# Placing the normalisation of the first two attention blocks, in three parts, later in the order of events

## The diff under test

In the order of events, a block's normalisation may not begin before a given half stage: 22 for the first block, 28 for the second; the third's place (50) stays. For the first two blocks the normalisation is no longer one event on VectorE: the event N issues the first transpose, ND the reciprocal and the multiply, and a new event NF the last transpose. O comes three places after N and not two. What follows in the list (OD, the rounds of the layer norm, FT, FH, FG) follows later too. The operations are the same.

```diff
         NORM_ROUNDS, NORM_PACE = 5, 4
+        IN_PARTS = (0, 1)
+        NORMALISE_FROM = (22, 28, len(HALVES) + 2)
         ROUTE_ROUNDS = 4
...
                     if w != LAST_BLOCK:
-                        first = max(k + 1, len(HALVES) + 2) if w == LAST_BLOCK - 1 else k + 1
-                        small.extend((first + 2 * m, step, w) for m, step in enumerate(("N", "O")))
+                        first = max(k + 1, NORMALISE_FROM[w])
+                        steps = ((0, "N"), (2, "NF"), (3, "O")) if w in IN_PARTS else ((0, "N"), (2, "O"))
+                        small.extend((first + m, step, w) for m, step in steps)
...
-                late = (reads[reads_late[0]], reads_late[1]) if reads_late else None
+                late = (reads[reads_late[0]], reads_late[1]) if reads_late and reads_late[0] in reads else None
...
+        in_parts = {}
+
         def dve_event(dve, kind, i):
...
+            elif kind == "N" and i in IN_PARTS:
+                in_parts[i] = normalise(dve, i)
+                advance(in_parts[i], 1)
+            elif kind == "ND" and i in IN_PARTS:
+                advance(in_parts[i], 2)
+            elif kind == "NF":
+                finish(in_parts[i])
             elif kind == "ND":
                 finish(normalise(dve, i))
```

## The program it belongs to

```python
x = x + 0.5 * ffn(layernorm(x))      # 8 experts, top 2, 128 -> 512 -> 128
# attention, 16 heads of 8
scores = einsum('bhqd,bhkd->bhqk', q, k) * rel_emb[clip(|i - j|, 0, 16)]
attn = softmax(where(causal, -inf, scores) / sqrt(8))
ctx = einsum('bhqk,bhkd->bhqd', attn, v)
x = x + (ctx @ Wo + bo)
x = x + 0.5 * ffn(layernorm(x))
```

## Where the time went without the edit

| | before |
|---|---|
| median of 3 runs | 277.64 us (276.64 to 278.85) |
| the profiled execution | 276.54 us, span 274.8 us on its slowest core |
| granted TensorE clock | 0.994 to 1.0 on all cores |
| TensorE busy | 252.7 us (92%) |
| VectorE busy | 228.3 us (83%) |
| ScalarE busy | 200.0 us (73%) |
| GpSimd busy | 83.7 us (30%) |
| chain that ended last | PE 50%, DVE 26%, ACT 9%, issue 6% |
| readings of the scores' bands (L1403) | first at 131.8 us, last at 209.5 us |

### One profiled run, no edit

One profiled execution on the slowest core, in us unless ns is written; L12 is line 12 of the kernel. 1 busy time (PEld: TensorE's weight loads), 2 busy tenths in 40 slices (PEclk: granted clock), 3 DMA queues, 4 the chain that ended last, 5 costly groups with the idle time before them and its releaser, 6 DMA issues.

```text
span 274.8 us, 7747 instructions; the slowest of 8 cores (272.9 to 274.8 us)
## 1 busy us (share of the span) xinstructions
PE 252.7 (92%) x3014; PEld 190.1 (69%) x3040; DVE 228.3 (83%) x676; ACT 200.0 (73%) x376; POOL 83.7 (30%) x105
## 2 busy tenths in 40 slices
PE   8899899999999999997899798969999999999994
PEld 4576677776577766763567575746777769987893
DVE  3476999998789999998967879898778658877974
ACT  2378999887999889958486446445667788976980
POOL 6153003000014006435999624333346002200000
PEclk9999999999999999999999999999999999999999
DMA  7995000000000000000000000000000000000000
GB/s 142 242 342 178 4 1 2 2 0 2 1 2 0 4 2 0 4 0 2 0 4 2 1 2 4 0 2 2 1 2 2 2 4 2 0 4 19 2 2 19
DMA packets 3219, 6.94 MB, mean 25 GB/s; under 512 B 240, under 2 KB 1904, under 8 KB 3184
## 3 DMA queue, kind: packets, MB, share of 16 engines
q1 hardware_dynamic: 3184, 6.45, 8.3%
HBM read 6.19 MB, written 0.26 MB: 23 GB/s over the span
## 4 chain that ended last, share of the span: by engine, by line
PE 50%; DVE 26%; ACT 9%; issue 6%; DMA 5%; SPq 4%; DVEq 0%; ACTq 0%
DVE mid_lo L723 7%; PE PS L1288 7%; DMA stage_km<-w 5%; PE PS L1270 5%; PE PS L506 4%; PE PS L490 4%; PE PS L508 4%; PE PS L509 4%; ACT shared L616 4%; PE PS L491 4%; PE PS L489 3%; PE PS L1273 3%; DVE X L733 3%; PE PS L1234 3%; DVE shared L1403 2%
## 5 line engine op out<-in xcount | busy, mean ns | idle before, releaser
L616 ACT ACTIVATE shared<-PS,par 128x512 f32<-128x512 f32 (+1 forms) x128 | 73.0, 599 | 7.1 <-PE PS L491 4.9
L723 DVE TENSOR_TENSOR mid_lo<-shared,mid_hi 128x512 bf16<-128x512 f32 (+1 forms) x96 | 69.6, 732 | 9.9 <-ACT mid_hi L623 4.5
L1316 ACT ACTIVATE PT<-PS 128x512 f32<-128x512 f32 x80 | 45.1, 596 | 31.5 <-PE PS L1273 18.9
L506 PE MATMUL PS<-weights,mid_hi 128*128 128x128 bf16 x384 | 66.0, 219 | 0.8 <-DVE X L733 0.8
L508 PE MATMUL PS<-weights,mid_hi 128*128 128x128 bf16 x384 | 65.9, 219 | 0.0
L509 PE MATMUL PS<-weights,mid_lo 128*128 128x128 bf16 x384 | 65.9, 219 | 0.0
L619 ACT ACTIVATE mid_hi<-PS,par 128x512 bf16<-128x512 f32 x64 | 47.1, 736 | 0.0
L490 PE MATMUL PS<-t_lo,weights 128*128 128x512 bf16 (+1 forms) x128 | 41.7, 326 | 1.1 <-issue 0.5
L491 PE MATMUL PS<-t_hi,weights 128*128 128x512 bf16 (+1 forms) x128 | 41.7, 326 | 0.0
L489 PE MATMUL PS<-t_hi,weights 128*128 128x256 bf16 (+1 forms) x115 | 36.9, 321 | 3.8 <-ACT shared L616 1.9
L506 PEld LDWEIGHTS PS<-weights,mid_hi 128*128 128x128 bf16 x384 | 37.6, 98 | 3.1 <-DVE X L733 1.0
(11 more groups left out here) (169 smaller groups left out, 464.1 us busy)
## 6 DMA issues: line engine op xcount, KB each, us to landing
stage_km<-w SPq DMA_DIRECT2D x8, 512.0 KB, 12.7
par<-p SPq DMA_DIRECT2D x1, 904.5 KB, 13.1
X<-x SPq DMA_DIRECT2D x2, 256.0 KB, 7.5
c<-k SPq DMA_DIRECT2D x1, 297.0 KB, 3.2
out<-X SPq DMA_DIRECT2D x2, 128.0 KB, 2.0
par<-p SPq DMA_DIRECT2D x1, 236.5 KB, 5.5
```

The lines of the kernel that those rows point to most:

```text
L506: pe.matmul(o, m_h, w2_hi[:, e, ht, :], start=(ht == 0 and t == 0), stop=False, skip_group_check=True)
L616: act.activation(units_of(n, c, q, ht, ht + 1)[:, 0, :], bank[ht][:, 0:width], ACT.Relu, bias=b1[:, HT * e + ht:HT * e + ht + 1]).then_inc ...
L723: dve.tensor_tensor(lo, units, hi, ALU.subtract).then_inc(f["lo_dve"], 1)
L1316: act.activation(PT[:, i % RING, :, :], bank[4 + i % 2].rearrange("p (j q) -> p j q", j=4), ACT.Exp).then_inc(a["exp_done"], 1)
```

## Measured

Change in run time: +0.38%.

The changed kernel takes 278.23 us (median of 21 runs) against 277.42 us (median of 21 runs): a ratio of 1.0038, 95% interval 1.0025 to 1.0052. It is slower by about 0.4%: 0.8 us by the medians, 1 us by the ratio, where 1.6 us less had been forecast. In some executions the cores of one die run at a much lower clock and the time is 17 to 31 us longer; ratios, intervals and counts of core spans leave these executions out.

The account below looks back on a forecast made before the run. TensorE and VectorE were taken to share the limit during attention. The terms, 1.7 - 0.3 + 0.4 + 1.5 - 1.7, gave 1.6 us saved, so 276.0 us, with a range of 273.6 to 278.3 us.

Parts of the forecast that it names:

- The first normalisation's idle time goes: First block's normalisation: two transposes and a multiply, 2.7 us, held readings up; TensorE's 1.66 us wait should go, about 1.7 us gained.
- 0.3 us lost at half stages 19 to 21: Half stages 19 to 21: no units are ready, so VectorE was expected to bind and 0.3 us be lost again.
- 0.4 us gained around 22 to 25: Half stages 22 to 25: first block's three parts replace the second block's whole normalisation; perhaps 0.4 us gained.
- 1.5 us from where the layer norm had stood: Layer norm's old place, costing TensorE 1.90 us: second block's parts, about 2 us, replace it; 1.5 us expected back.
- The layer norm in its late place costs 1.7 us: Half stage 34 onwards: nearly 5 us of steps exceed VectorE's 1.44 us free of 8; 1.7 us new TensorE idle time.
- The strongest slower way: Held layer norm steps and reading of blocks three and four starve TensorE by 4 us, gains smaller: 278.8 us; no separate chance.

## Review

### Why the prediction was wrong

The forecast was 276.0 us: 3.3 us gained on the way to the layer norm, 1.7 us lost in it. The changed kernel took 278.23 us against 277.42 (ratio 1.0038), because its late layer norm runs into an addition on GpSimd; with no round of the layer norm at the one half stage (37) where it does, and nothing else edited, it took 273.93 us, 1.5% faster than before.

| layer norm | normalisations as before | normalisations as changed |
|---|---|---|
| at its old place | 277.42 us (ratio 1) | not possible, it follows the second block |
| old place, collision avoided | 0.9940 | |
| late place, five rounds in a row | 1.0066 | 1.0038 (the change) |
| late place, collision avoided | 0.9897 | 0.9853 |

- **The first normalisation's idle time goes, 1.7 us: right.** TensorE's 1.66 us of idle time is gone, and the reading of half stage 16 begins 1.7 us earlier. Its cause was only half seen: the 0.99 us multiply in that normalisation was itself held by a GpSimd addition. It ends at 156.28 us, the addition (from 154.24 us) at 156.13 us, and free it takes 0.29 us. With the normalisation late but whole, and no addition beside it, TensorE did not stand idle behind it at all.
- **0.3 us lost at half stages 19 to 21, 0.4 us gained around 22 to 25, 1.5 us from where the layer norm had stood: right in the sum.** The four terms gave 3.3 us. At half stage 32 the changed kernel was 4.7 us ahead with one projection of 1.16 us still owed: 3.5 us. The single sizes were less good, and that they cancel is partly luck: with the owed projection taken off where there was one, the lead was 1.7 us at half stage 16, 0.9 us at 22, 2.2 us at 28 and 3.5 us at 32, so 0.8 us lost, then 1.3 us and 1.3 us gained.
- **The layer norm in its late place costs 1.7 us because nearly 5 us of steps don't fit: this step failed.** At full clock it cost all 3.5 us, of which 2.08, 0.32 and 0.65 us are seen as TensorE idle time. And the reason was wrong. The forecast compared VectorE's free time in a window with the length of the steps, and counted a held 1.78 us step as if it were work: without the hold the steps add up to 3.1 us. The work does fit: with no round at half stage 37 the same steps in the same stretch left none of the 2.08 us, 3.2 of the 3.5 us came back (half stage 47 was read at 65.7 and not at 68.9 us), and the late place was no worse than the old one (ratio 0.9897 against 0.9940, layer norm moved alone, both without the collision). What costs is one step that reads two operands from SBUF and is issued just behind a stage's maximum, while GpSimd makes its 1.89 us addition: it waited to the addition's end, 1.78 us in place of 0.16, and the next reading and TensorE waited with it. The same happened to the step that makes the low half of the next layer's input, 1.61 us in place of 0.42, which the move had put behind a later stage's maximum.
- **TensorE's clock: missing from the sum.** Behind the 2.08 us of idle time the granted clock fell on seven of eight cores, to 0.59 in the mean of one 4 us window. A fallen core took 275.12 us and one at full clock 273.81 us. Eight extra matmuls in that idle time kept the clock on all eight cores of the profiled execution and took the ratio from 1.0038 to 0.9989. The kernel before loses clock as well, at its own 1.90 us of idle time: 59 of 104 core spans that were taken beside the runs with extra matmuls were below 0.998, at 274.91 us for those at 0.994 against 273.88 at full clock. By these spans cores at full clock show no difference between the kernels (273.81 and 273.88 us), and the measured 1 us would be what the clock adds at the slowest of eight cores: falls that are somewhat more frequent (97 of 152 core spans), dearer, and more often double (below 0.99 in 16 of 152 against 6 of 104). This last split is not shown. The two sets of spans were not taken together, another set of the kernel before has 273.56 us at full clock, and the first fall of each double one in the profiled execution of the changed kernel lay before 24 us, where the kernels don't differ.
- **The strongest slower way, a layer norm with a step held up again and TensorE starved by 4 us, at 278.8 us: this is what happened, near enough.** The new idle time was 3.05 us and not 4. It named the held step, though not GpSimd as what holds it, and gave it the smaller chance, although the held 1.78 us row of the kernel before already stood behind a stage's maximum, with the addition running from 179.73 to 181.62 us beside it. The rounds keep their order relative to each other, so one could read from the order of events that a round would again follow directly on a maximum, at half stage 37.

On the held steps the Trainium skill, SBUF — State Buffer, Who interferes with whom, says that a VectorE instruction with two SBUF inputs contends with a GpSimd instruction that reads SBUF, and calls this "an exclusive lock". The traces agree: the held step ended at 190.60 us and the addition at 190.58. No run here took the addition itself away; what is shown is that moving the steps out of its way, in four kernels, removed or shortened the wait.

### What to carry to other kernels

When small VectorE work is moved in a fixed order of events, look first at what GpSimd does at the new place and not at how much VectorE time is free there: one half stage decided between 278.2 and 273.9 us. A row that is many times as long as its like (here 1.78 us for a step of 0.16 us) may be a wait and not work, and then it can be moved away. And where an idle gap may drop TensorE's clock, count that as a term of its own, about 1.3 us per fall on a core here.

### What was not expected of the hardware

- Which VectorE steps GpSimd's 1.89 us addition holds. Held to its end were, in the changed kernel, a scalar_tensor_tensor on two elements (1.78 us), a multiply of 128x128 (1.63 us) and a subtraction of 128x256 (1.61 us), and in the kernel before the same multiply in the first block (0.99 us), all with two operands in SBUF. Not held while an addition ran from 154.24 to 156.13 us in the kernel before: a transpose at 154.26 (0.71 us) and a reciprocal at 155.00 (0.26 us), each with one input; nor a reduction from PSUM at 181.49 in the changed kernel (1.23 us, as at other places), with the addition running from 180.89.
- Behind an idle gap of 1.9 to 2.1 us the clock fell on some cores and not on others of the same execution, at the same place of the same program: three of eight before, seven of eight after.
